# The last two stages of a GNN kernel: branch two ahead of branch one, means on Pool, leaky ReLU folded into PE

**Trace summary.** The page is one execution under the profiler, slowest core; times in us unless marked ns, Lnnn a source line. Parts: engine busy times, 40 slices in busy tenths (PEclk is TensorE's granted clock), DMA queues, the critical chain, the costliest instruction groups (busy, mean ns, idle before and its releaser), DMA issues. The chain is left out here.

```text
span 2364.9 us, 43959 instructions
## 1 busy us (share of the span) xinstructions
PE 1545.5 (65%) x8119; PEld 1147.3 (49%) x8119; DVE 1708.9 (72%) x6985; ACT 592.3 (25%) x1718; POOL 1701.0 (72%) x1794
## 2 busy tenths in 40 slices
PE   5566666666666666665776676666666666666675
PEld 4333433343343443343446666655566655566542
DVE  8777777777777777777657776777777777777767
ACT  5222222222222222222462212212221222212213
POOL 6777777777777777776457777777777777777733
PEclk8778888888888888887778888898888899988986
DMA  5333333333333333333034444444444444444421
GB/s 177 91 91 90 92 91 91 92 89 92 91 90 92 92 89 92 91 90 78 28 100 120 118 119 117 119 118 119 118 117 119 118 119 117 117 120 118 116 73 60
DMA packets 214454, 240.60 MB, mean 102 GB/s; under 512 B 97210, under 2 KB 165562, under 8 KB 214426
## 3 DMA queue, kind: packets, MB, share of 16 engines
q0 software_dynamic: 79872, 164.11, 28.0%
q1 hardware_dynamic: 134182, 76.07, 11.8%
q10 hardware_dynamic: 372, 0.12, 0.0%
HBM read 226.85 MB, written 13.26 MB: 102 GB/s over the span
## 5 line engine op out<-in xcount | busy, mean ns | idle before, releaser
L495 POOL DMA_INDIRECT rows<-table,indices x832 | 801.6, 964 | 258.6 <-issue 255.8
L543 POOL DMA_INDIRECT rows<-table,indices x832 | 793.2, 953 | 267.4 <-issue 243.3
L762 PE MATMUL ps<-onehot,msg 128*97 128x128 f32 x1664 | 290.4, 329 | 392.4 <-DVE sum_feat L1018 389.4
L762 PEld LDWEIGHTS ps<-onehot,msg 128*97 128x97 f32 x1664 | 234.4, 197 | 551.4 <-DVE sum_feat L1018 529.8
L668 ACT ACTIVATE ends<-ps,is_end 128x96 f32<-128x96 f32 x832 | 215.6, 342 | 829.8 <-PE ps L846 826.4
L752 PE MATMUL ps<-w_edge,stream 128*128 128x384 f32 x832 | 412.7, 633 | 0.0
L1106 DVE TENSOR_TENSOR_SCAN scanned<-stream,ps 96x512 f32<-96x512 f32 x208 | 252.8, 1215 | 198.3 <-PE ps L838 195.7
L990 DVE TENSOR_TENSOR pre<-rows,ps 128x768 f32<-128x768 f32 x208 | 198.5, 954 | 234.1 <-DMA rows<-table,indices 231.5
L838 PE MATMUL ps<-ident,rows 128*96 128x128 f32 x832 | 147.6, 305 | 278.5 <-DMA rows<-table,indices 277.7
L1085 DVE TENSOR_SCALAR onehot<-columns,dst_rel 128x128 f32<-128x128 f32 x832 | 248.8, 299 | 97.5 <-PE ps L854 91.9
L1009 DVE TENSOR_SCALAR onehot<-columns,dst_rel,gate 128x128 f32<-128x128 f32 x832 | 285.9, 344 | 31.7 <-DVE gate L999 16.3
(11 more groups left out here) (112 smaller groups left out, 1211.1 us busy)
## 6 DMA issues: line engine op xcount, KB each, us to landing
stream<-same_dst SPq DMA_DIRECT2D x208, 192.0 KB
rows<-table,indices POOLq DMA_INDIRECT x1664
stream<-in_edge_attr_t SPq DMA_DIRECT2D x208, 64.0 KB, 2.1
indices<-in_src_lanes SPq DMA_DIRECT2D x416, 2.0 KB, 1.7
table<-rows SPq DMA_DIRECT2D x13, 386.0 KB, 3.4
table<-pre SPq DMA_DIRECT2D x13, 384.0 KB, 2.5
stream<-inv_degree SPq DMA_DIRECT2D x13, 192.0 KB, 2.8
out<-x_nodes SPq DMA_DIRECT2D x13, 192.0 KB, 1.9
```

What stands on the lines that cost most here:

```text
L495: nc.gpsimd.indirect_dma_start(rows[:, slot, j * ROW0:(j + 1) * ROW0], None, table0[:, :], bass.IndirectOffsetOnAxis(ap=indices[:, slot, j ...
L543: nc.gpsimd.indirect_dma_start(rows[:, slot, j * ROW1:(j + 1) * ROW1], None, table1[:, :], bass.IndirectOffsetOnAxis(ap=indices[:, slot, j ...
L762: last = nc.tensor.matmul(ps[0:D + 1, 4 + slot % 2, j * P:(j + 1) * P], msg[:, slot % 2, j, :], onehot[:, slot % 2, j, :], start=True, sto ...
```

**Timings so far.**

| | before |
|---|---|
| time, median of 3 | 2356.19 us (2355.14 to 2358.79) |
| span of the profiled execution | 2364.9 us |
| busy over the span | PE 65%, DVE 72%, ACT 25%, POOL 72% |
| 2292 to 2328 us, product stage | PE 32.48 us busy, DVE 30.71, ACT 7.12, POOL 0.79; granted clock 0.93 |
| 2328 to 2362 us, finish | PE 11.42 us busy, DVE 24.12, ACT 15.69, POOL 19.38; granted clock 0.50 |
| means of one on DVE | mean product L1121 675 ns, addition L1127 677, statistics L1134 672 to 691, scaled sum L1159 962, leaky maximum L1167 927 |
| means of one on ACT | copy L678 593 ns, scaling L689 806, copy L695 489 |
| means of one on POOL | last addition L560 1385 and 1618 ns |

**Reference program.**

```python
def _forward(x, edge_index, W_self1, W_neigh1, W_pool, b_pool, W_self2, W_neigh2, g1, beta1, g2, beta2):
    ...
    deg = jax.ops.segment_sum(jnp.ones((src.shape[0],), x.dtype), dst, num_segments=n)
    agg_sum = jax.ops.segment_sum(x[src], dst, num_segments=n)
    h_mean = agg_sum / jnp.maximum(deg, 1.0)[:, None]
    out1 = x @ W_self1 + h_mean @ W_neigh1
    out1 = _batch_norm(out1, g1, beta1)
    hp = jax.nn.relu(x @ W_pool + b_pool)
    agg_max = jax.ops.segment_max(hp[src], dst, num_segments=n)
    h_max = jnp.where(deg[:, None] > 0, agg_max, 0.0)
    out2 = x @ W_self2 + h_max @ W_neigh2
    out2 = _batch_norm(out2, g2, beta2)
    return jax.nn.leaky_relu(out1 + out2, negative_slope=LEAKY_SLOPE)
...
x = x + _L1_gnn_ref(h, edge_index, ...)
```

**Patch.**

- The product stage runs branch two's product three chunks ahead of branch one's, with semaphores of their own.
- Pool, not DVE, multiplies the sums by the inverse degree, in place in `sum_feat`, and the inverse degrees are loaded into a ring of four buffers instead of two.
- DVE takes the statistics of branch two in the chunk after, those of branch one four later; each branch is aggregated once its own are there, branch two first.
- In the finish ACT makes 0.99 max(s, 0) from the sum s. PE multiplies s by 0.01 I and that part by I into one PSUM tile, which turns both to rows of nodes; DVE adds the tile to `x_nodes` straight from PSUM. The copy on ACT, the leaky maximum on DVE and the addition on Pool are gone.
- The loops are written out for all 13 chunks.

```diff
@@ -139,7 +139,7 @@
         u_chunk = sb("u_chunk", [D + 1, 2, CHUNK])
         y_tile = sb("y_tile", [P, 2, 4, D])
         out_rows = rows
-        mean_chunk, scaled1, summed_parts = u_chunk, u_chunk, h_chunk
+        scaled1, summed_parts, positive = u_chunk, h_chunk, scanned
         stats = sb("stats", [P, 2, 4, 6])
         mv = sb("mv", [P, 2, 4, 2])
         rstd = sb("rstd", [P, 2, 4])
@@ -162,6 +162,7 @@
         columns = sb("columns", [P, P])
         lane = sb("lane", [P, 1])
         ones = sb("ones", [P, P])
+        leak = sb("leak", [D, D])
         w_table0 = sb("w_table0", [D + 1, ROW0])
 
 
...
@@ -313,6 +315,8 @@
         same = onehot[:, :, :, :].rearrange("p a b c -> p (a b c)")[:, 0:ET]
         N_EDGE_LOADS = 4
         N_TABLE_WEIGHTS, N_EDGE_WEIGHTS, N_NODE_WEIGHTS = 5, 5 + 2 * GROUP, 15
+
+        AHEAD = 3
         X_PIECES = ((0, 1), (1, 4), (4, 8), (8, NCH))
 
         def as_row(v):
@@ -420,20 +424,15 @@
             sp.dma_start(inv_degree.rearrange("(p t) -> p t", p=P), degree[:, :]).then_inc(inverse_stored, 16)
             sp.wait_ge(inverse_stored, 16)
 
-            def load_inverse(step):
-                at, slot, turn = step.item()
-                wait(sp, out_mean, at - 1)
-                sp.dma_start(stream[0:D, slot, :],
-                             inv_degree[bass.ds(at * CHUNK, CHUNK)].partition_broadcast(D))\
-                  .then_inc(inverse_loaded[slot], 16)
-            walk_nodes(sp, 0, load_inverse)
-
-            def store_out(step):
-                if (c := step.item(3)):
-                    at, slot, turn = c
-                    wait(sp, finish_added, at + 1)
-                    sp.dma_start(out[:, bass.ds(at * 4, 4), :], x_nodes[:, bass.ds(at * 4, 4), :]).then_inc(finish_stored[slot], 16)
-            walk_nodes(sp, 3, store_out)
+            for c in range(NCH):
+                if c >= RING:
+                    sp.wait_ge(out_mean, c - RING + 1)
+                sp.dma_start(stream[0:D, c % RING, :], inv_degree[c * CHUNK:(c + 1) * CHUNK].partition_broadcast(D))\
+                  .then_inc(inverse_loaded[c % RING], 16)
+
+            for c in range(NCH):
+                sp.wait_ge(finish_added, c + 1)
+                sp.dma_start(out[:, c * 4:c * 4 + 4, :], x_nodes[:, c * 4:c * 4 + 4, :]).then_inc(finish_stored[c % 2], 16)
             sp.wait_ge(finish_stored[0], 16 * ((NCH + 1) // 2))
             sp.wait_ge(finish_stored[1], 16 * (NCH // 2))
 
@@ -447,6 +446,8 @@
             pool.wait_ge(consts_made, 3)
             nc.gpsimd.affine_select(out=ident[:, :], in_=ident[:, :], compare_op=ALU.not_equal, fill=1.0,
                                     base=0, pattern=[[-1, P]], channel_multiplier=1).then_inc(consts_made, 1)
+            pool.wait_ge(consts_made, 4)
+            nc.gpsimd.tensor_scalar(leak[:, :], ident[0:D, 0:D], 0.01, None, ALU.mult).then_inc(consts_made, 1)
             nc.gpsimd.iota(columns[:, :], [[1, P]], 0, 0, allow_small_or_imprecise_dtypes=True)\
               .then_inc(columns_made, 1)
             nc.gpsimd.iota(lane[:, :], [[0, 1]], 0, 1, allow_small_or_imprecise_dtypes=True)\
@@ -546,20 +547,17 @@
             walk_edges(pool, 0, gather1)
 
 
+            pool.wait_ge(sums_added, ET)
+            for c in range(NCH):
+                chunk = sum_feat[0:D, c * CHUNK:(c + 1) * CHUNK]
+                pool.wait_ge(inverse_loaded[c % RING], 16 * (c // RING + 1))
+                nc.gpsimd.tensor_tensor(chunk, chunk, stream[0:D, c % RING, :], ALU.mult).then_inc(out_mean, 1)
+
+
             pool.wait_ge(norm_coefficients, 2)
             nc.gpsimd.tensor_scalar(bn_c[:, 0:2], bn_mv[:, :, 1], BN_EPS, None, ALU.add).then_inc(norm_rstd, 1)
             pool.wait_ge(norm_rstd, 1)
             nc.gpsimd.tensor_tensor(bn_rstd[:, :], bn_c[:, 0:2], power[0:D, 0:2], ALU.pow).then_inc(norm_rstd, 1)
-
-
-            def finish(step):
-                if (c := step.item(3)):
-                    at, slot, turn = c
-                    wait(pool, finish_leaky, at + 1)
-                    chunk = x_nodes[:, bass.ds(at * 4, 4), :]
-                    nc.gpsimd.tensor_tensor(chunk, chunk, y_tile[:, slot, :, :], ALU.add).then_inc(finish_added, 1)
-            walk_nodes(pool, 3, finish)
-
 
         @block.scalar
         def _(act):
@@ -671,30 +669,26 @@
             walk_edges(act, 1, edges1)
 
 
-            def outs(step):
-                if (c := step.item(2)):
-                    at, slot, turn = c
-                    wait(act, out_products, at + 1)
-                    nc.scalar.activation(sum_feat[0:D, bass.ds(at * CHUNK, CHUNK)], ps[0:D, 2 + slot, :], ACT.Copy)\
-                      .then_inc(out_kept, 1)
-            walk_nodes(act, 2, outs)
+            for c in range(NCH):
+                act.wait_ge(out1_product, c + 1)
+                nc.scalar.activation(sum_feat[0:D, c * CHUNK:(c + 1) * CHUNK], ps[0:D, 2 + c % 2, :], ACT.Copy)\
+                  .then_inc(out1_kept, 1)
 
 
             act.wait_ge(norm_coefficients, 6)
-
-            def finish(step):
-                if (c := step.item(0)):
-                    at, slot, turn = c
-                    wait(act, finish_summed, at - 1)
-                    nc.scalar.activation(scaled1[0:D, slot, :], sum_feat[0:D, bass.ds(at * CHUNK, CHUNK)],
+            for c in range(NCH + 1):
+                if c < NCH:
+                    if c >= 2:
+                        act.wait_ge(finish_summed, c - 1)
+                    nc.scalar.activation(scaled1[0:D, c % 2, :], sum_feat[0:D, c * CHUNK:(c + 1) * CHUNK],
                                          ACT.Identity, bias=bn_c[:, 2:3], scale=bn_a[:, 0:1]).then_inc(finish_scaled1, 1)
-                if (c := step.item(2)):
-                    at, slot, turn = c
-                    wait(act, finish_turned, at + 1)
-                    wait(act, finish_added, at - 1)
-                    nc.scalar.activation(y_tile[:, slot, :, :].rearrange("p t f -> p (t f)"), ps[:, 6 + slot, 0:4 * D],
-                                         ACT.Copy).then_inc(finish_evac, 1)
-            walk_nodes(act, 2, finish)
+                if c >= 1 and c <= NCH:
+                    b = c - 1
+                    act.wait_ge(finish_summed, b + 1)
+                    if b >= 2:
+                        act.wait_ge(finish_turned, b - 1)
+                    nc.scalar.activation(positive[:, b % 2, :], summed_parts[0:D, b % 2, :], ACT.Relu, scale=0.99)\
+                      .then_inc(finish_positive, 1)
 
 
         @block.tensor
@@ -862,30 +856,34 @@
             pe.wait_ge(maxima_added, ET)
             pe.wait_ge(update_kept, NCH)
 
-            def outs(step):
-                at, slot, turn = step.item()
-                h = h_feat[0:D, bass.ds(at * CHUNK, CHUNK)]
-                wait(pe, out_kept, at - 1)
-                wait(pe, out2_kept, at - 1)
-                nc.tensor.matmul(ps[0:D, 4 + slot, :], w_neigh[:, 1, :], max_feat[:, bass.ds(at * CHUNK, CHUNK)],
-                                 start=True, stop=True)
-                nc.tensor.matmul(ps[0:D, 2 + slot, :], w_self[:, 0, :], h, start=True, stop=False)
-                wait(pe, out_mean, at + 1)
-                nc.tensor.matmul(ps[0:D, 2 + slot, :], w_neigh[:, 0, :], mean_chunk[0:D, slot, :],
-                                 start=False, stop=True).then_inc(out_products, 1)
-            walk_nodes(pe, 0, outs)
-
-
-            def finish(step):
-                if (c := step.item(1)):
-                    at, slot, turn = c
-                    wait(pe, finish_summed, at + 1)
-                    wait(pe, finish_evac, at - 1)
-                    for j in range(4):
-                        last = nc.tensor.transpose(ps[:, 6 + slot, j * D:(j + 1) * D],
-                                                   summed_parts[0:D, slot, j * P:(j + 1) * P], ident[0:D, 0:D])
-                    last.then_inc(finish_turned, 1)
-            walk_nodes(pe, 1, finish)
+            for c in range(NCH + AHEAD):
+                if c < NCH:
+                    if c >= 2:
+                        pe.wait_ge(out2_kept, c - 1)
+                    nc.tensor.matmul(ps[0:D, 4 + c % 2, :], w_neigh[:, 1, :], max_feat[:, c * CHUNK:(c + 1) * CHUNK],
+                                     start=True, stop=True).then_inc(out2_product, 1)
+                if c >= AHEAD:
+                    b = c - AHEAD
+                    if b >= 2:
+                        pe.wait_ge(out1_kept, b - 1)
+                    nc.tensor.matmul(ps[0:D, 2 + b % 2, :], w_self[:, 0, :], h_feat[0:D, b * CHUNK:(b + 1) * CHUNK],
+                                     start=True, stop=False)
+                    pe.wait_ge(out_mean, b + 1)
+                    nc.tensor.matmul(ps[0:D, 2 + b % 2, :], w_neigh[:, 0, :], sum_feat[0:D, b * CHUNK:(b + 1) * CHUNK],
+                                     start=False, stop=True).then_inc(out1_product, 1)
+
+
+            pe.wait_ge(consts_made, 5)
+            for c in range(NCH):
```

(104 more changed lines are left out.)

**Estimate beforehand.** The prediction took PE to set the pace in the product stage and become the bound in the finish. Its terms, -5 us and +2.5 us, summed to -2.5 us, giving 2354 us as likeliest, range 2347 to 2363.

**Outcome.** About level: a run takes 0.35% more time than it did.

| | before | after |
|---|---|---|
| time, median of 5 | 2358.78 us (2355.14 to 2359.35) | 2366.53 us (2364.91 to 2369.6) |
| profiled execution | span 2364.9 us | 2367.5 us, span 2365.5 us |

The changed kernel takes 1.0035 times as long, 95% interval 1.0023 to 1.0048: slower by 7.75 us between the medians. 2354 us (2347 to 2363) was forecast.

A forecast was written before the change was run, and what follows sets the result against it.

The forecast's parts named there:

- the clock rise after one or two chunks: Finish: PE starts at the lower clock, one to two chunks at 3.5 us, the rest at 1.85, about 26.5 us.
- The product stage would end about 5 us earlier: Product stage: last product near 2320 instead of 2324.4, one aggregation instead of two behind it; normalisation starts about 5 us earlier.
- The clock was to rise some 7 us after the first product: Product stage: PE runs without pause from 2282.98; four products at 1.7 us, then 35 at 0.86 after the rise.
- Pool's means and DVE might hold each other up: Product stage: milder way to slower, Pool's means and DVE delaying each other; no size given; slower in all 0.22.
- PE would be the bound in the finish: Finish: eight full matmuls, 16 passes a chunk, estimated at 3.5 us at the lower clock and 1.85 at the upper.
- 27.8 was forecast: Finish: 26.5 us of chunks, 0.8 for the first Relu and 0.5 for the last addition; 2.5 us longer than before.
- The strongest way to slower: Finish: clock stays at its lower level, 13 x 3.5 = 45 us instead of 26.5, giving 2372 us; slower in all 0.22.
- -5, +2.5 and nothing: Whole kernel: -5 us before the normalisation, +2.5 us in the finish, no term behind it; sum -2.5 us.

**Why the prediction was wrong.**

The main cause: in the new finish TensorE made 16 passes for each chunk at its lower clock of 1.2 GHz, 0.213 us a pass and 3.41 us a chunk, from the first chunk to the last, and nothing else in that stage was near it. The finish grew from 27.1 to 47.7 us. The forecast let the clock rise after one or two chunks; that is the step that failed. With seven unused products put into the idle stretch ahead of it, so that the clock never fell, the same finish took 26.6 us and the kernel went from 1.0035 to 0.9955 times the time before.

- The product stage would end about 5 us earlier, since four products of branch two and one of branch one stand ahead of the first mean: right, and the gain somewhat larger. From the first product to the first scaling of the finish it took 39.7 us instead of 46.1; in a kernel with the changed product stage alone it took 40.4, and the kernel was 4.0 us faster between the medians (0.998 times, interval 0.9969 to 0.999). The clock was to rise some 7 us after the first product. It rose after 4.9 us in the profiled execution of the changed kernel, whose first products still stood at the upper level, and after 5.8 to 6.2 us in five more kernels with the same stage.
- Pool's means and DVE might hold each other up: they did not. Pool's 13 means took 1.26 us each, and meanwhile DVE's addition took 0.69 us and its statistics 0.68, as before (0.68 and 0.67 to 0.69). The Trainium skill, in "SBUF — State Buffer", section "SBUF: two separate sides", has the port pair that DVE and GpSimd share locked for the whole of an instruction, with the other engine blocked, when a DVE operation with two SBUF inputs meets a GpSimd operation that reads SBUF. The trace agrees: DVE's operations in this stage read one SBUF input each, and the scaled sum, with two, averaged 0.96 us beside Pool's additions in the old finish and 0.75 us in the new one, where Pool is silent.
- PE would be the bound in the finish, with 16 passes at 3.5 us a chunk at the lower clock: right, 3.41 measured.
- The clock would rise after one or two chunks and the rest take 1.85 us each, 26.5 us for all 13: this is the step that failed. They took 44.4 us. The rise was taken over from the product stage, where before the change the clock had risen 6.9 us after the first mean's product, as if any unbroken stretch of matmuls would bring it back. Here PE was busy for 44.66 of 47.66 us and the granted clock was 0.50 throughout. The products stream 512 columns behind each load of 96 weight columns; the finish streams 96 behind a load of 128. With 128 columns streamed in each pass, and only the PSUM tile wider with it, the clock did rise, 4 us into the finish, and the finish took 28.7 us. From the start of the first Relu on that is 27.1 us, where 27.8 was forecast. So the forecast would have fitted a stream of another form; the price of a chunk at the upper clock, 1.85 us, was right (1.80 measured with the clock kept up). The Trainium skill, in "TensorE: Matmul & The Clock Gate", section "What's actually happening", has PE's clock held down by default and released by activity. The trace agrees in the product stage, where the granted clock rose from 0.50 to 1.00 while PE worked; in the finish PE worked all the time and it stayed at 0.50, and there the measurement decides.
- The strongest way to slower, 13 chunks at 3.5 us with the clock down, was what happened: 44.4 us. The time given for it, 2372 us, was 5.5 us too high: the 6.5 us at the end of the kernel (next point) were missing, the product stage gained 1.4 us more and the finish grew 0.4 us less than forecast, and the forecast started from 2356.2 us, the median of three executions, where that of five is 2358.8.
- Missed: the end of the kernel. Pool made the last addition before, and its closing DRAIN takes 9.6 us from the start of that addition; the span ended 8.8 us behind the addition. In the changed kernel Pool's last work is in the normalisation and the DRAIN is hidden; the span ends 2.3 us behind the addition. That is a gain of 6.5 us. A tiny operation put back on Pool at the end brought a tail of 9.1 us, and 1.0071 (1.0046 to 1.0096) instead of 1.0035 (1.0023 to 1.0048) times the time before.

The sum as measured: -6.4 us in the product stage, +20.6 in the finish, -6.5 behind it, +7.7 together; between the medians it is +7.75, with an interval of 5.4 to 11.3. The forecast had -5, +2.5 and nothing. What makes the clock come back was settled only as far as the two forms go, 96 and 128 columns streamed behind 128 weight columns; whether it is the columns themselves or something that goes with them, such as the fuller PSUM tile, wasn't tried.

**What to carry to other kernels.**

When work is moved to PE, price it at both clocks, and don't take the upper one from a stretch with matmuls of another form: look for a row of the same form, or expect the lower clock if PE comes in from a pause. Where PE pauses between two stages, a few unused wide matmuls in the pause can be worth more than they cost (here 7 products took 21 us off the finish, and the kernel from 1.0035 to 0.9955 times the time before), and padding a short stream to the width of its weight load (96 to 128 columns) did nearly as much, 19 us, with the same number of passes. At the end of a kernel look at what lies behind the last useful instruction, and let Pool finish its work early.

**What the runs showed of the hardware.**

- TensorE, busy for 44.66 us on end, stood at 1.2 GHz all that time with passes of 96 columns behind 128 weight columns (granted clock 0.50), and the same stream stood at 2.4 GHz throughout its 26.6 us when it was entered at the upper clock (1.00). With 128 columns streamed it was entered at 0.50 and stood at 1.00 from 4 us on.
- At the lower clock a pass took 0.213 us with 128 weight columns and either 96 or 128 streamed ones: the 32 more were free. At the upper clock one of 96 was about half of that (32 of them in 3.60 us).
- GpSimd's closing DRAIN took 8.9 to 9.6 us from the start of Pool's last operation, and ended 8.6 us behind that operation's end, whether it had been 0.23, 0.72 or 0.99 us long. With Pool last at work the span ended 8.8 to 9.1 us behind the last addition, otherwise 2.3 us in the changed kernel.
